# The attention products of a cross-attention and FFN kernel, contracted over 77 or over 128 rows

## The chip, the cores and the metric

The kernel runs on all 8 cores of one Trainium2 chip, each on its own 1,024 of the 8,192 rows of the input, with no exchange between them. The time is that of the slowest core, in microseconds on the device. TensorE, VectorE, ScalarE, GpSimd and SyncE are written PE, DVE, ACT, POOL and SP in the profile; each runs its own list of instructions in order, and semaphores order them against each other.

## The reference

The input x is 4 x 2048 x 512 (float32), the context 4 x 77 x 512, the mask 4 x 2048 x 77.

```
n   = layernorm(x)
q   = n Wq^T + bq ; k = ctx Wk^T + bk ; v = ctx Wv^T + bv
a   = softmax(where(mask == 0, -inf, q k^T / sqrt(512)))      # 77 wide
x   = x + (a v) Wo^T + bo
h   = gelu( bq32(layernorm(x)) bq32(w_fc)^T + b_fc )          # 512 -> 2048
out = x + bq32(h) bq32(w_proj)^T + b_proj                     # 2048 -> 512
```

bq32 rounds each run of 32 values to a common exponent with 3 bits of mantissa.

## The kernel before, in words

A core's 1,024 rows are two groups of four tiles of 128 rows. The weights of the query side are folded into the keys (`keys`), and the weights Wo and the bias bo into the values (`values`), so that the attention of a tile is three steps: scores of 77 columns from the turned tile (`scores`, line 817), a softmax (`scores_out`, `exps`, `probs_scale`), and a product of the turned probabilities with the values, 77 rows by 512 columns in float32 (`attend`, line 860).

The steps that the change touches, in their order:

- `values` (lines 797 to 806) on TensorE makes the 77x512 values in the bank `proj_ps`: four chunks of 128 rows (line 802), then a product of one row that adds bo (line 804). ScalarE moves them to `vals` in `values_out` (line 529).
- `probs_turned` (line 832) turns the probabilities of two tiles in `proj_ps`, 128 columns by 77; ScalarE moves them to `probsT` in `probs_out` (line 524). There are four such pairs.
- `attn_seed` (line 539) writes the tile of x into the bank, and `attend` (line 860) adds the product on top, one for each of the eight tiles. A float32 product stands as two instructions in the trace. `attn_out` (line 544) moves the result to `x1`, from which the second layernorm (`ln2_bn`, line 1211) starts.
- GpSimd's `prepare` (lines 407 to 424) fills the constants before its first real work, `w_scale` of the first quarter of w_fc (line 340).

Beside the attention, VectorE reduces and rounds the FFN's weights (lines 1079, 1104, 1114), and TensorE turns them (line 747). Then follow the FFN's products (lines 886 and 926). All orders are written out by hand, one list for each engine (lines 608 to 729 for ScalarE, 931 to 1053 for TensorE, 1236 to 1324 for VectorE, 426 to 452 for GpSimd); the loads go through SyncE's queue in a fixed order (lines 297 to 330). A wait stands where a step needs it and is passed as soon as the semaphore has reached its count. `idle` (line 837) is a product whose result is overwritten; it marks banks as written and keeps TensorE at work.

Of the kernel before, what the change touches and what calls it, by code (L numbers as in the profile page):

```python
# [7 lines left out]
ACT = mybir.ActivationFunctionType  # L8
AX = mybir.AxisListType
F32 = mybir.dt.float32  # L10
# [4 lines left out]
P = 128  # L15
E = 512
HID = 2048
B, S, S2 = 4, 2048, 77
CORES = 8
CORE_ROWS = B * S // CORES  # L20
TILES = 4
GROUPS = CORE_ROWS // (TILES * P)
# [81 lines left out]
def tile_of(T):  # L104
    return T // TILES, T % TILES


def xattn_ffn(nc, x, mask, ctxT, WkT, WqN, WvT, WoT, bq, bk, bv, bo, w_fc, b_fc, w_proj, b_proj, out):
    with ExitStack() as ctx:
        def sb(name, shape, dt):  # L110
            return ctx.enter_context(nc.sbuf_tensor(name, shape, dt))

        def ps(name, shape, dt):
            return ctx.enter_context(nc.psum_tensor(name, shape, dt))

        def sem(name):
            return ctx.enter_context(nc.semaphore(name))
# [21 lines left out]
        vT = sb("vT", [P, KC, S2], F32)  # L139
        keysT = sb("keysT", [P, KC, S2], F32)  # L140
        key_bias = sb("key_bias", [P, S2], F32)
        vals = sb("vals", [S2, E], F32)
        xin = [sb(f"xin{g}", [P, TILES, E], F32) for g in range(GROUPS)]
        mask_in = [sb(f"mask_in{g}", [P, TILES * S2], I32) for g in range(GROUPS)]
        mask_add = [sb(f"mask_add{g}", [P, TILES, S2], F32) for g in range(GROUPS)]
# [5 lines left out]
        nmax = sb("nmax", [P, ALL_TILES], F32)  # L151
        ssum = sb("ssum", [P, ALL_TILES], F32)
        rsum = sb("rsum", [P, ALL_TILES], F32)
        probsT = [sb(f"probsT{g}", [S2, TILES * P], F32) for g in range(GROUPS)]
        x1 = [sb(f"x1_{g}", [P, TILES, E], F32) for g in range(GROUPS)]
        bn2 = sb("bn2", [P, ALL_TILES, 6], F32)
        mv2 = sb("mv2", [P, ALL_TILES, 2], F32)
# [27 lines left out]
        proj_ps = ps("proj_ps", [P, E], F32)  # L185
# [14 lines left out]
        mask_loaded = [sem(f"mask_loaded{g}") for g in range(GROUPS)]  # L200
        primed, job_done, job_out, keys_centred = (sem(n) for n in ("primed", "job_done", "job_out", "keys_centred"))
        vals_done, vals_ready = sem("vals_done"), sem("vals_ready")
        mask_step, mask_ready = sem("mask_step"), sem("mask_ready")
        ln1_stats, ln1_mv, ln1_var, rstd1_ready = (sem(n) for n in ("ln1_stats", "ln1_mv", "ln1_var", "rstd1_ready"))
        sc_done, sc_ready = sem("sc_done"), sem("sc_ready")
# [127 lines left out]
        def _(pool):  # L333
# [73 lines left out]
            def prepare():  # L407

                nc.gpsimd.memset(ident[:, :], 0.0).then_inc(zero_ready, 1)
                pool.wait_ge(zero_ready, 1)  # L410
                nc.gpsimd.affine_select(out=ident[:, :], in_=ident[:, :], compare_op=ALU.not_equal, fill=1.0,
                                        base=0, pattern=[[-1, P]], channel_multiplier=1).then_inc(ident_ready, 1)
                nc.gpsimd.memset(minus_mean[:, :], -1.0 / E).then_inc(mean_ready, 1)
                nc.gpsimd.memset(bproj_rest[:, :], 0.0).then_inc(rest_zeroed, 1)
                nc.gpsimd.memset(unscale_rows[:, :], 1.0 / UNSCALE).then_inc(rest_zeroed, 1)
                nc.gpsimd.memset(bproj_part[:, :], 0.0).then_inc(rest_zeroed, 1)
                nc.gpsimd.memset(bands[:, :], -1.0).then_inc(band_step, 1)
                pool.wait_ge(band_step, 1)
                nc.gpsimd.affine_select(out=bands[:, :], in_=bands[:, :], compare_op=ALU.is_ge, fill=0.0,
                                        base=1920, pattern=[[-16, 248]], channel_multiplier=1).then_inc(band_step, 1)  # L420
                pool.wait_ge(band_step, 2)
                nc.gpsimd.affine_select(out=bands[:, :], in_=bands[:, :], compare_op=ALU.is_ge, fill=0.0,
                                        base=15 - 1920, pattern=[[16, 248]], channel_multiplier=-1).then_inc(bands_ready, 1)
                pool.wait_ge(const_ready, 1)

            prepare()
            for n in range(0, 3):
                w_scale("wfc", n)
# [26 lines left out]
        def _(act):  # L455
# [65 lines left out]
            def probs_out(n):  # L521
                g, t = tile_of(2 * n)
                act.wait_ge(pt_done, n + 1)
                nc.scalar.activation(probsT[g][:, t * P:(t + 2) * P], proj_ps[0:S2, t * P:(t + 2) * P], ACT.Copy)\
                    .then_inc(probs_ready, 1)

            def values_out():
                act.wait_ge(vals_done, 1)
                nc.scalar.activation(vals[:, :], proj_ps[0:S2, :], ACT.Copy).then_inc(vals_ready, 1)

            def attn_seed(g, t):

# [94 lines left out]
            attn_seed(0, 0)  # L627
            turn_away("wfc", 2, 0)
            values_out()
            probs_out(0)  # L630
            cut_bias(0)
            attn_seed(0, 1)
# [3 lines left out]
            attn_seed(0, 2)  # L636
            cut_bias(1)
            probs_out(1)
            job_away("xT1", 1)
            attn_seed(0, 3)  # L640
# [12 lines left out]
            turn_away("x", 0, 0)  # L653
            attn_seed(1, 0)
            probs_out(2)
            exps(3)
            seed(0, 1)
# [712 lines left out]
```

## Time and profile before

| | us |
|---|---|
| three runs | 148.19, 148.5, 158.74; median 148.5 |
| profiled execution, its own time | 147.81 |
| its slowest core (core 1), first to last instruction | 146.1 |
| spans of cores 0 to 7 | 144.2, 146.1, 144.7, 145.5, 144.4, 143.0, 145.2, 145.1 |
| mean granted clock of cores 0 to 7 | 0.998, 0.976, 0.961, 0.988, 0.998, 0.976, 0.973, 0.997 |
| busy on core 1 | PE 123.3, DVE 111.6, ACT 91.4, POOL 41.7 |

"Granted clock" is the share of TensorE's full 2.4 GHz that it was given; 0.50 is its 1.2 GHz level. Busy time overlaps between engines, and matmuls overlap each other in their pipeline, so a busy share says little about what decides. The chain of waits follows the work that ended last back from the end; a stretch view gives each engine's busy time, the granted clock and the DMA's share between two times.

### The profile page before, as it was taken

How to read it: one execution, taken by the hardware profiler on the slowest of the kernel's cores; microseconds unless marked ns; L12 is line 12 of the kernel's file. 1: busy time of each engine (PE TensorE's matmuls, PEld its weight loads, DVE VectorE, ACT ScalarE, POOL GpSimd, SP SyncE). 2: the span in 40 equal slices, each digit the busy share in tenths (PEclk: the TensorE clock that was granted, in tenths of full speed). 3: DMA queues.
4: the chain of work that ended last, by engine and by line, in shares of the span. 5: the costliest groups of instructions: out<-in, count | busy, mean ns of one | idle time of the engine just before them, and what ended most of it. 6: DMA issues, size and time to landing. Idle time of an engine off the chain costs nothing.

```text
span 146.1 us, 2012 instructions; the slowest of 8 cores (143.0 to 146.1 us)
## 1 busy us (share of the span) xinstructions
PE 123.3 (84%) x741; PEld 71.4 (49%) x741; DVE 111.6 (76%) x129; ACT 91.4 (63%) x142; POOL 41.7 (29%) x63
## 2 busy tenths in 40 slices
PE   0089598799998899779478989999998999999990
PEld 0034397699824378644135435544444444445440
DVE  0127766997899697899999999999999769994000
ACT  0000072608276659999999999999998295606611
POOL 7001102023775367333205022038024420200000
PEclk9999999999999569999999999999999999999999
DMA  1999999999999868000000160000793599749211
GB/s 16 236 273 291 344 354 241 280 338 339 234 365 335 289 208 296 16 4 0 0 0 0 35 117 0 4 0 0 153 90 67 108 218 195 153 78 215 80 72 72
DMA packets 23057, 22.34 MB, mean 153 GB/s; under 512 B 16388, under 2 KB 16772, under 8 KB 22408
## 3 DMA queue, kind: packets, MB, share of 16 engines
q1 hardware_dynamic: 23048, 22.22, 56.5%
q8 instruction: 6, 0.10, 0.3%
q14 instruction: 3, 0.02, 0.1%
HBM read 16.22 MB, written 2.10 MB: 125 GB/s over the span
## 4 chain that ended last, share of the span: by engine, by line
DVE 36%; PE 35%; DMA 14%; issue 6%; SPq 3%; POOL 3%; ACT 1%; DVEq 0%
DVE q_raw L1104 10%; DMA w_in<-in_w_fc 10%; PE proj_ps L926 8%; PE attn_ps L926 8%; DVE q_val L1114 6%; DVE h_top L1120 5%; PE fc_ps L886 5%; DVE h_val L1127 5%; DVE q_top L1079 4%; DMA hqT<-h_val 4%; PE attn_ps L817 2%; PE proj_ps L802 2%; PE turn_ps L747 2%; PE fc_ps L778 2%; PE proj_ps L860 2%
## 5 line engine op out<-in xcount | busy, mean ns | idle before, releaser
L886 PE MATMUL fc_ps<-wfcT,xqT 128*128 128x512 bf16 x128 | 29.8, 379 | 3.0 <-ACT fc_ps L582 2.6
L886 PEld LDWEIGHTS fc_ps<-wfcT,xqT 128*128 128x128 bf16 x128 | 12.0, 97 | 19.5 <-issue 5.7
L1104 DVE SCALAR_TENSOR_TENSOR q_raw<-w_in,q_mid 128x2048 bf16<-128x2048 f32 x8 | 18.3, 2282 | 2.7 <-POOL q_mid L342 2.7
L594 ACT ACTIVATE hid<-fc_ps 128x1024 f32<-128x1024 f32 x16 | 16.4, 1024 | 4.0 <-PE fc_ps L886 4.0
L1127 DVE SCALAR_TENSOR_TENSOR h_val<-hid,h_val 128x2048 bf16<-128x2048 f32 x7 | 16.0, 2287 | 2.7 <-POOL h_val L355 2.7
L1079 DVE TENSOR_REDUCE q_top<-w_in 128x64 f32<-128x2048 f32 x7 | 15.9, 2279 | 2.0 <-DMA w_in<-in_w_fc 2.0
L582 ACT ACTIVATE fc_ps<-bfc 128x1024 f32<-128x1024 f32 x16 | 16.5, 1032 | 0.2
L926 PE MATMUL proj_ps<-wpT,hqT 128*128 128x512 bf16 x68 | 16.2, 379 | 0.4 <-DMA hqT<-h_val 0.4
L837 PE MATMUL attn_ps<-identb 128*128 128x512 bf16 x26 | 8.6, 491 | 8.8 <-DVE identb L1234 7.7
L1120 DVE TENSOR_REDUCE h_top<-hid 128x64 f32<-128x2048 f32 x7 | 15.9, 2278 | 0.0
L926 PE MATMUL attn_ps<-wpT,hqT 128*128 128x512 bf16 x68 | 15.5, 379 | 0.0
L747 PE MATMUL turn_ps<-identb,q_val 128*128 128x128 bf16 x160 | 12.7, 224 | 1.7 <-ACT wfcT L502 1.1
L353 POOL TENSOR_SCALAR h_pow<-h_top 128x64 f32<-128x64 int16 x7 | 6.9, 980 | 24.5 <-DVE h_top L1120 20.8
L747 PEld LDWEIGHTS turn_ps<-identb,q_val 128*128 128x128 bf16 x160 | 10.8, 102 | 5.1 <-DVE q_val L1114 3.0
L1114 DVE TENSOR_TENSOR q_val<-q_raw,q_mid 128x2048 bf16<-128x2048 bf16 (+1 forms) x12 | 12.7, 1057 | 0.4
L463 ACT ACT_TABLE_LOAD x1 | 1.3, 1283 | 18.2 <-PE fc_ps L794 18.2
L340 POOL TENSOR_SCALAR q_pow<-q_top 128x64 f32<-128x64 int16 x8 | 3.5, 443 | 25.0 <-DVE q_top L1079 14.3
L1167 DVE BATCH_NORM_STATS2 bn<-xin 128x6 f32<-128x512 f32 x8 | 5.4, 686 | 6.9 <-DMA xin<-in_x 6.7
L926 PEld LDWEIGHTS attn_ps<-wpT,hqT 128*128 128x128 bf16 x68 | 6.6, 98 | 7.6
L926 PEld LDWEIGHTS proj_ps<-wpT,hqT 128*128 128x128 bf16 x68 | 6.5, 98 | 7.7 <-DMA hqT<-h_val 0.7
L837 PEld LDWEIGHTS attn_ps<-identb 128*128 128x128 bf16 x26 | 3.0, 120 | 13.6 <-DVE identb L1234 7.7
L817 PE MATMUL attn_ps<-keysT,hid 128*128 128x77 f32 x64 | 8.1, 275 | 0.0
(104 smaller groups left out, 212.6 us busy)
## 6 DMA issues: line engine op xcount, KB each, us to landing
w_in<-in_w_proj SPq DMA_DIRECT2D x4, 1024.0 KB, 14.8
w_in<-in_w_fc SPq DMA_DIRECT2D x3, 1024.0 KB, 18.0
xin<-in_x SPq DMA_DIRECT2D x4, 512.0 KB, 17.7
out<-x SPq DMA_DIRECT2D x8, 256.0 KB, 3.6
w_in<-in_w_fc SPq DMA_DIRECT2D x4, 256.0 KB, 8.6
hid<-in_WkT SPq DMA_DIRECT2D x1, 1024.0 KB, 11.9
x<-in_WqN SPq DMA_DIRECT2D x1, 1024.0 KB, 16.7
x<-in_WvT SPq DMA_DIRECT2D x1, 1024.0 KB, 19.1
```

The source lines that it names most:

```text
L582: nc.scalar.activation(fc_ps[u][:, :], bfc[:, u * HALF:(u + 1) * HALF], ACT.Copy, scale=1.0 / UNSCALE)\
L594: nc.scalar.activation(hid[T % HID_RING][:, u * HALF:(u + 1) * HALF], fc_ps[u][:, :], ACT.Gelu, scale=UNSCALE).then_inc(staged, 1)
L747: mm = nc.tensor.transpose(turn_ps[k % 2][:, j * P:(j + 1) * P], src[:, col:col + P], identb[:, :])
L817: mm = nc.tensor.matmul(attn_ps[:, t * S2:(t + 1) * S2], xT[g][:, t, c, :], keysT[:, c, :], start=(c == 0), stop=(c == KC - 1))
L837: return nc.tensor.matmul(bank[:, :], identb[:, :], identb[:, :].rearrange("p (o n) -> p o n", o=1).broadcast_to([P, E // P, P]), start=Tr ...
L886: mm = nc.tensor.matmul(fc_ps[u][:, j * E:(j + 1) * E], xqT[:, T, c, :], wfcT[:, c, cols], start=False, stop=(c == KC - 1), skip_group_che ...
L926: mm = nc.tensor.matmul(bank[:, :], hqT[:, T % HQT_RING, c, :], wpT[:, c, :], start=False, stop=(c == HC), skip_group_check=True)
L1079: nc.vector.tensor_reduce(q_top[:, slot, :], w_in[:, w % W_RING, :].rearrange("p (b j) -> p b j", j=BLK), AX.X, ALU.max, apply_absolute_va ...
L1104: nc.vector.scalar_tensor_tensor(out=q_raw[:, 0:blocks * BLK].rearrange("p (b j) -> p b j", j=BLK), in0=src, scalar=SHRINK, in1=mid[:, :, ...
L1114: nc.vector.tensor_tensor(q_val[:, slot, 0:blocks * BLK].rearrange(shape, j=BLK // 2, w=2), q_raw[:, 0:blocks * BLK].rearrange(shape, j=BL ...
L1120: nc.vector.tensor_reduce(h_top[:, n % 2, :], hid[n % HID_RING].rearrange("p (b j) -> p b j", j=BLK), AX.X, ALU.max, apply_absolute_value= ...
L1127: nc.vector.scalar_tensor_tensor(out=h_val[:, n % H_RING, 0:WIDE].rearrange("p (b j) -> p b j", j=BLK), in0=hid[n % HID_RING].rearrange("p ...
```

## The change

The values and the turned probabilities get buffers of 128 rows in place of 77. GpSimd fills the three buffers with zeros once, at the end of its preparation. ScalarE writes the first 77 rows as before, behind one more wait, and the products of `attend` read whole buffers, so that they contract over 128 rows, of which 51 are zero. The text of `attend` does not change.

```diff
-        vals = sb("vals", [S2, E], F32)
+        vals = sb("vals", [P, E], F32)
...
-        probsT = [sb(f"probsT{g}", [S2, TILES * P], F32) for g in range(GROUPS)]
+        probsT = [sb(f"probsT{g}", [P, TILES * P], F32) for g in range(GROUPS)]
...
+        unused_zeroed = sem("unused_zeroed")
...
                                         base=15 - 1920, pattern=[[16, 248]], channel_multiplier=-1).then_inc(bands_ready, 1)
+                for zeroed in (vals, *probsT):
+                    nc.gpsimd.memset(zeroed[:, :], 0.0).then_inc(unused_zeroed, 1)
                 pool.wait_ge(const_ready, 1)
...
             def probs_out(n):
                 g, t = tile_of(2 * n)
                 act.wait_ge(pt_done, n + 1)
-                nc.scalar.activation(probsT[g][:, t * P:(t + 2) * P], proj_ps[0:S2, t * P:(t + 2) * P], ACT.Copy)\
+                act.wait_ge(unused_zeroed, 1 + GROUPS)
+                nc.scalar.activation(probsT[g][0:S2, t * P:(t + 2) * P], proj_ps[0:S2, t * P:(t + 2) * P], ACT.Copy)\
                     .then_inc(probs_ready, 1)
 
             def values_out():
                 act.wait_ge(vals_done, 1)
-                nc.scalar.activation(vals[:, :], proj_ps[0:S2, :], ACT.Copy).then_inc(vals_ready, 1)
+                act.wait_ge(unused_zeroed, 1 + GROUPS)
+                nc.scalar.activation(vals[0:S2, :], proj_ps[0:S2, :], ACT.Copy).then_inc(vals_ready, 1)
```

## Rows read from the trace of the kernel before

**Rows 1.** Cores view: span and mean granted clock.
```profile
core 0: 144.2 us, clock 0.998
core 1: 146.1 us, clock 0.976
core 2: 144.7 us, clock 0.961
core 3: 145.5 us, clock 0.988
...
core 6: 145.2 us, clock 0.973
core 7: 145.1 us, clock 0.997
```

**Rows 2.** Chain of waits, core 1: start us, us, what.
```profile
43.36 1.02 PE proj_ps L804 x2
...
46.36 1.20 PE attn_ps L860 x2
47.55 1.72 PE proj_ps L860 x2
```

**Rows 3.** Chain of waits, core 7.
```profile
46.47 0.86 PE attn_ps L860 x2
47.33 0.97 PE proj_ps L860 x2
```

**Rows 4.** Stretches, core 1: length, five engines' busy time, PEclk, DMA, GB/s.
```profile
46.40:46.80 0.40, 0.40 (x2) 0.00 (x0) 0.40 (x1) 0.40 (x2) 0.23 (x1) 0.94 1.12 352
46.80:47.20 0.40, 0.40 (x1) 0.15 (x1) 0.31 (x1) 0.40 (x2) 0.40 (x1) 0.50 1.05 323
```

**Rows 5.** Stretches, core 2.
```profile
44.00:46.00 2.00, 1.97 (x6) 0.85 (x5) 1.40 (x1) 1.77 (x4) 1.15 (x1) 0.69 1.02 321
```

**Rows 6.** Stretches, core 6.
```profile
44.00:46.00 2.00, 1.96 (x8) 1.07 (x7) 2.00 (x2) 2.00 (x5) 0.98 (x1) 0.82 1.04 329
```

**Rows 7.** VectorE in order of time, core 1: start us, us, instruction.
```profile
38.57 0.91 DVE L1191 SCALAR_TENSOR_TENSOR sc<-attn_ps,rstd,mask_add 128x77 f32<-128x77 f32 x4 [0.50 <-POOL mask_add L379]
...
60.31 0.91 DVE L1191 SCALAR_TENSOR_TENSOR sc<-attn_ps,rstd,mask_add 128x77 f32<-128x77 f32 x4 [0.38 <-PE attn_ps L817]
...
74.77 2.28 DVE L1120 TENSOR_REDUCE h_top<-hid 128x64 f32<-128x2048 f32 x1
```

**Rows 8.** VectorE in order of time, core 7.
```profile
38.69 0.91 DVE L1191 SCALAR_TENSOR_TENSOR sc<-attn_ps,rstd,mask_add 128x77 f32<-128x77 f32 x4 [0.44 <-POOL mask_add L379]
...
58.52 0.90 DVE L1191 SCALAR_TENSOR_TENSOR sc<-attn_ps,rstd,mask_add 128x77 f32<-128x77 f32 x4
```

**Rows 9.** VectorE in order of time, core 3.
```profile
58.15 0.90 DVE L1191 SCALAR_TENSOR_TENSOR sc<-attn_ps,rstd,mask_add 128x77 f32<-128x77 f32 x4
...
72.59 2.28 DVE L1120 TENSOR_REDUCE h_top<-hid 128x64 f32<-128x2048 f32 x1
```

**Rows 10.** Stretches, core 3.
```profile
72.00:74.00 2.00, 2.00 (x5) 0.91 (x4) 2.00 (x2) 1.95 (x3) 0.00 (x0) 0.50 0.00 0
```

**Rows 11.** Line 860, core 7: duration ns min/median/max, first and last start.
```profile
L860 PE MATMUL attn_ps<-vals,probsT x8: 590/592/595, 46.3 to 78.6; 77*128 77x512 f32 x8
```

**Rows 12.** Line 802, core 7.
```profile
L802 PE MATMUL proj_ps<-hqT,vT x8: 592/592/592, 39.9 to 42.9; 128*77 128x512 f32 x8
```

**Rows 13.** GpSimd in order of time, core 1.
```profile
1.51 0.52 POOL L414 MEMSET bproj_rest<- 128x512 f32 x1
...
3.42 0.39 POOL L422 TENSOR_SCALAR_AFFINE_SELECT bands<-bands 128x248 bf16<-128x248 bf16 x1
...
14.22 0.44 POOL L340 TENSOR_SCALAR q_pow<-q_top 128x64 f32<-128x64 int16 x1 [10.41 <-DVE q_top L1060]
```

**Rows 14.** Lines 508 and 1188, core 1: waits issued by themselves, ns.
```profile
L508 ACTq EVENT_SEMAPHORE  x1: 17/17/17, 45.5 to 45.5; - x1
...
L1188 DVEq EVENT_SEMAPHORE  x4: 50/50/50, 38.5 to 60.3; - x4
```
## The prediction

> **What bounds the kernel now.** I read four views, in this order. First the spans and granted clocks of the eight cores [rows 1]: the time is that of the slowest, here core 1 with 146.1 us. Its execution took 147.81 us, so 1.7 us lie around the span; the median of the three runs shown is 148.5 us and the lowest 148.19, so the profiled execution is 0.4 to 0.7 us quicker than a usual one. Sums below start from 147.81.
>
> Second the chain of waits. In the stretch that the change touches it runs through TensorE: the values product, its last member (one row of bias, 1.02 us), ScalarE's eviction, the turned probabilities, then the attention products of line 860 [rows 2]. From the second block of scores (line 1191) on it runs through VectorE, and at the end through TensorE again. So the eight products that the change touches lie where TensorE decides, at least the first pair.
>
> Third the same place on a core that lost nothing. Core 7 runs the first pair in 0.86 and 0.97 us [rows 3], core 1 in 1.20 and 1.72 [rows 2]. What differs is the clock: on core 1 it is 0.94 in the slice 46.40 to 46.80 and 0.50 in the next [rows 4], so it fell to the 1.2 GHz level at about 46.76 (0.06 x 0.4 us / 0.5 before the slice's end), 0.4 us after the first product began by the chain. Cores 2 and 6 show the same fall at 44.76 (0.31 x 2 / 0.5 = 1.24 us before 46) and 45.28 (0.18 x 2 / 0.5 = 0.72 us before 46) [rows 5, 6]; the other five show none here, with the same instructions.
>
> Fourth, what a fall costs, by VectorE's rows in order of time. From the first block of scores to the second core 1 takes 60.31 - 38.57 = 21.74 us and core 7 58.52 - 38.69 = 19.83 us [rows 7, 8]. The fall therefore costs **1.9 us**, all of it on the path. From the second block to the first reduction of line 1120 core 1 takes 74.77 - 60.31 = 14.46 us with a full clock; core 3 takes 72.59 - 58.15 = 14.44 us [rows 9] although its clock is at 0.50 in 72 to 74 us [rows 10]. A fall that late costs nothing, since VectorE is the bound there.
>
> **The change, part by part.**
>
> *Sixteen product instructions (8 tiles, two each) with 128 rows in place of 77.* On core 7 those with 77 rows have a median of 592 ns, at most 595 [rows 11]; the values product has 128 rows, the same 512 columns and the same type, and takes 592 ns [rows 12]. Bounds: 0, and 16 x 3 ns. I take 0. The same holds for the weight loads, which lie beside products. What can change is how much work TensorE shows while the clock hangs in the balance; this is the only large term: 0 or 1.9 us for each core whose fall is prevented.
>
> *Three zero fills on GpSimd*, 128x512 f32 each, ahead of its wait for the constants. The equal fill of line 414 takes 0.52 us, so 3 x 0.52 = 1.6 us. GpSimd's preparation ends at 3.8 us and it then idles 10.41 us until 14.22 us [rows 13]; the fills end near 5.4 us. Cost 0. If that cover were gone, the first scale of the weights would be late by 1.6 us, and with it VectorE's first quantization and the turns behind it.
>
> *One more wait in front of five ScalarE instructions* (the eviction of the values, four of turned probabilities). The semaphore has long reached its count, so only the issue costs. Between the bounds that the trace has for a wait issued by itself, 17 ns on ScalarE and 50 ns on VectorE [rows 14], I take about 0.04 us. Two of the five are on the path (values, first probabilities, [rows 2] between the bias row and the first product): 0.03 to 0.10 us, say **+0.1**. The third opens the second pair, which on undisturbed cores lies behind VectorE, and the last two lie in stretches where VectorE is late. Queued behind each is the next ScalarE piece, which inherits 0.04 us where ScalarE is full. No DMA moves and no buffer changes its bytes per partition, since a tensor of 77 rows takes the columns of all 128 anyway.
>
> *The fall.* What ran before it on core 1: a bias product that uses one row, a gap until the eviction is done, turns of the probabilities and of x, and 0.4 us of the attention products. The change makes only that last piece fuller, 128 rows for 77. Five cores run exactly the same and don't fall, so the stretch is close to whatever decides; a small gain can tip some cores but not all. It can't tip those whose fall is due to the one-row product and the gap. Bound: no fall prevented (0) to all three prevented.
>
> Here the rule speaks against the change: the Trainium skill, TensorE: Matmul & The Clock Gate, Part 1, says that the unit that sets the clock watches how busy the engine is, and warns only of idle gaps. By that rule filling rows would prevent no fall, and the time stays at 147.81 plus the waits. The trace leans the other way: in the slice in which core 1's clock falls TensorE is busy for all of the 0.40 us [rows 4], so it is no idle stretch that the fall follows at once.
>
> The same page, on the peak-current limit, says that "all-zero or all-ones operands don't trip it", so that what flows counts and not only how many rows are used. By that, zero rows would be worth nothing here either; no run shows it yet.
>
> **The sum.** Without any fall in this place core 1 would end at 146.1 - 1.9 = 144.2 us, and core 3, which has none now, would be the last with 145.5, then core 7 with 145.1 [rows 1]. Cores 2 and 6 end at 144.7 and 145.2 with their fall and are never last. So even a complete success gains only 146.1 - 145.5 = 0.6 us: 145.5 + 1.7 + 0.1 = 147.3 us. One fall on core 0 or 1 gives 146.1 + 1.7 + 0.1 = 147.9. A fall on core 3 gives 145.5 + 1.9 + 1.7 + 0.1 = 149.2, on core 7 148.8. One execution can't say which core is hit in the next; the runs shown, from 148.19 us, fit a mixture of these cases.
>
> **Forecast (chance 0.42): falls become rarer, not gone.** 147.9 us, own range 147.3 to 148.8; 0.4% under the median, no change that can be measured.
>
> **The rivals.**
>
> *Nothing changes for the clock (0.33).* Rows don't count, or zeros don't. For it: the rule above, and that the 0.4 us are a small part of what ran. Against it: what ran before the fall is, apart from the turns and the gap, all products that fill the array partly (one row, 77 rows). Time: as before plus waits, 148.3 us (147.9 to 149.2).
>
> *The falls are gone on all cores (0.13).* For it: the only fall worked out against its product comes within the first pair, which is where rows are added. Against it: the change fills only the last 0.4 us of what ran before that fall. 147.3 us.
>
> *Slower (0.12).* The two extra waits sit exactly where TensorE idles, between the bias row and the first product; they lengthen its gap by up to 0.10 us, and more cores cross the line, the late ones among them. It decides from the point at which core 3 or 7 falls. Price 1.9 us on core 3: 149.2 us, 0.5% above the median. For it: those two are not far from the cores that fell. Against it: fuller products stand at the other end of the same stretch.
>
> **How the numbers follow.** The predicted time is the forecast's, 147.9. The range reaches from just under the complete success (147.0) to core 3's fall (149.2) and leaves out the outer half of the slower case and what no row shows. A change of 2%, about what a measurement of this kernel can tell from none, would be 145.5 or 151.5 us. No case reaches the first, since core 3 alone stands at 147.3; the second would take a second fall on the path of the latest core (149.2 + 1.9 = 151.1). So 0.02 faster, 0.94 the same, 0.04 slower.
>
> **What would show it.** The products of line 860 with 128 rows at 590 to 595 ns each at full clock; 60% more would break the first step. Three fills ending before 6 us and the first scale of the weights still at about 14.2 us; a later one breaks the second. The distance from the first to the second block of scores at 19.8 to 19.9 us on cores without a fall (0.1 more for the waits), and near 21.8 where the clock is 0.50 after the first product. Fewer than three cores with the latter supports the forecast, none the third case, three or more the first rival; one execution alone can't separate these, several must. The prediction is wrong if the span changes with every core's distance at 19.9, for then something outside this stretch moved.

## The result, and the profile after

| us | kernel before | change |
|---|---|---|
| executions of the first comparison | 148.19, 148.5, 153.74, 158.74 | 153.37, 153.9, 155.7, 155.72 |
| spans of cores 0 to 7, profiled execution | [rows 1] | 145.1, 145.4, 143.2, **154.0**, 144.6, 145.8, 144.9, 142.8 |

The change came out slower, by a ratio of 1.036 (95% interval 1.027 to 1.045), where 147.9 us and no measurable change had been forecast. This ratio leaves out executions held for disturbed, and so sets 153.37 and 153.9 us against 148.19 and 148.5 us, the two shortest of the kernel before; by the medians of all four the change stands at 154.8 against 151.12 us. The experiments show what that means.

The profiled execution of the change took 155.72 us. Its cores:

```profile
core 2: 143.2 us, clock 0.988
core 3: 154.0 us, clock 0.931
core 4: 144.6 us, clock 0.974
core 5: 145.8 us, clock 0.977
core 6: 144.9 us, clock 0.988
core 7: 142.8 us, clock 0.988
```

One core has all of the loss, and the other seven lie where those of [rows 1] lay without a fall. So the question is what core 3 did, not what the kernel does. Its chain of waits (start us, us, what):

```profile
7.06 16.23 DMA x<-in_WqN
23.29 0.04 issue
23.33 7.05 PE fc_ps L787 x32
...
32.90 3.44 PE fc_ps L799 x16
...
37.19 3.43 PE attn_ps L822 x16
40.62 1.71 PE fc_ps L783 x8
...
52.60 1.02 PE proj_ps L809 x2
53.62 0.02 issue
53.64 0.60 ACT vals L534
...
55.60 0.86 PE attn_ps L865 x2
56.46 0.97 PE proj_ps L865 x2
```

(Lines moved by up to 5: 787 is the keys' product, 865 the attention product.) The attention products are at full speed, 0.86 and 0.97 us as in [rows 3]. The loss is made 30 us earlier. The keys' 32 products take 7.05 us; core 0 of the same execution needs 3.80:

```profile
23.33 7.03 PE L787 MATMUL fc_ps<-kT,x 128*128 128x77 f32 x32 [1.67 <-DMA x<-in_WqN]
```

```profile
21.38 3.80 PE L787 MATMUL fc_ps<-kT,x 128*128 128x77 f32 x32 [0.92 <-DMA x<-in_WqN]
```

The bracket is the idle time of TensorE ahead of the keys, while the folded query weights come in: 1.67 us on core 3, 0.92 on core 0. The stretch view of core 3 shows the clock (length; busy time of PE, PEld, DVE, ACT, POOL; granted clock; DMA; GB/s):

```profile
20.00:22.00 2.00, 1.66 (x15) 1.42 (x14) 2.00 (x1) 1.02 (x4) 0.00 (x0) 1.00 0.91 265
22.00:24.00 2.00, 0.67 (x4) 0.67 (x4) 0.71 (x2) 0.29 (x1) 1.09 (x2) 0.86 0.94 311
24.00:26.00 2.00, 2.00 (x11) 2.00 (x11) 1.97 (x2) 0.00 (x0) 0.00 (x0) 0.50 1.07 419
...
42.00:44.00 2.00, 2.00 (x12) 2.00 (x11) 0.00 (x0) 1.64 (x4) 1.75 (x4) 0.52 0.95 252
44.00:46.00 2.00, 2.00 (x20) 2.00 (x20) 0.00 (x0) 1.45 (x3) 0.28 (x1) 1.00 0.83 287
```

The clock falls to its 1.2 GHz level at 23.4 us, just as the keys begin, and returns at 43.9 us, although TensorE is busy in all but 0.67 us of those 20 (it waits for ScalarE once, ahead of the second turn of w_fc). The first scores arrive late, and VectorE shows what is lost (core 3, then core 7):

```profile
47.61 0.92 DVE L1196 SCALAR_TENSOR_TENSOR sc<-attn_ps,rstd,mask_add 128x77 f32<-128x77 f32 x4 [5.73 <-PE attn_ps L822]
...
67.52 0.90 DVE L1196 SCALAR_TENSOR_TENSOR sc<-attn_ps,rstd,mask_add 128x77 f32<-128x77 f32 x4
```

```profile
36.45 0.91 DVE L1196 SCALAR_TENSOR_TENSOR sc<-attn_ps,rstd,mask_add 128x77 f32<-128x77 f32 x4 [1.29 <-POOL mask_add L380]
...
56.28 0.90 DVE L1196 SCALAR_TENSOR_TENSOR sc<-attn_ps,rstd,mask_add 128x77 f32<-128x77 f32 x4
```

Core 3 stands 9 to 11 us behind the others at its first scores and stays so. From there to the second block it takes 67.52 - 47.61 = 19.91 us, core 7 19.83: the undisturbed distance of [rows 8]. In this execution no core has the 21.7 us of [rows 7] (seven have 19.76 to 19.94 us, core 4 has 20.26 without a fall, and why stays open); the fall at the first attention products, three of eight cores before, is on none. I call the fall ahead of the keys the **early fall** from here on.

The parts of the change in the trace are shown next: the attention products on core 7 by their line (durations min/median/max in ns), the added wait there, the chain of waits of core 7 at the eviction, and GpSimd in order of time on core 3.

```profile
L865 PE MATMUL attn_ps<-vals,probsT x8: 592/592/592, 44.1 to 76.9; 128*128 128x512 f32 x8
```

```profile
L533 ACTq EVENT_SEMAPHORE  x1: 17/17/17, 38.1 to 38.1; - x1
```

```profile
42.26 0.02 issue
42.29 0.60 ACT vals L534
```

```profile
3.75 0.52 POOL L426 MEMSET vals<- 128x512 f32 x1
4.21 0.99 POOL L426 MEMSET probsT<- 128x512 f32 x2
13.99 0.44 POOL L341 TENSOR_SCALAR q_pow<-q_top 128x64 f32<-128x64 int16 x1 [8.79 <-DVE q_top L1065]
```

The products take 592 ns with 128 rows as with 77 [rows 11]. The fills end at 5.2 us, and the first scale starts at 13.99 us, as before [rows 13]. The added wait takes 17 ns at 38.1 us, 4 us before the eviction is due, so the eviction still follows TensorE by 0.02 us: the wait costs nothing on the path there. The four waits of `probs_out` take 17 ns each too.

### The profile page after: what moved, and what is told of

The parts are those of the page before. It is cut to its first block, busy times and chain, and to the rows that moved or that the text cites. A ratio compares the mean times of both kernels' runs of the same rounds, so it can differ in the third digit from the quotient of the medians.

```text
span 154.0 us, 2020 instructions; the slowest of 8 cores (142.8 to 154.0 us)
## 1 busy us (share of the span) xinstructions
PE 129.1 (84%) x741; PEld 78.7 (51%) x741; DVE 111.6 (72%) x129; ACT 91.6 (60%) x142; POOL 41.6 (27%) x66
## 4 chain that ended last, share of the span: by engine, by line
PE 41%; DVE 31%; DMA 14%; issue 5%; SPq 4%; ACT 2%; DVEq 0%
DMA x<-in_WqN 11%; DVE q_raw L1109 8%; PE proj_ps L931 7%; PE attn_ps L931 7%; PE fc_ps L799 5%; DVE h_top L1125 5%; PE fc_ps L787 5%; DVE q_val L1119 5%; PE fc_ps L891 4%; DVE h_val L1132 4%; DMA hqT<-h_val 4%; PE attn_ps L822 3%; PE proj_ps L807 2%; PE turn_ps L752 2%; DVE q_top L1079 2%
## 5 line engine op out<-in xcount | busy, mean ns | idle before, releaser
L842 PE MATMUL attn_ps<-identb 128*128 128x512 bf16 x26 | 7.9, 462 | 11.3 <-DVE identb L1239 9.6
L752 PE MATMUL turn_ps<-identb,q_val 128*128 128x128 bf16 x160 | 13.5, 233 | 1.3 <-ACT wfcT L505 0.7
L752 PEld LDWEIGHTS turn_ps<-identb,q_val 128*128 128x128 bf16 x160 | 11.5, 107 | 4.8 <-issue 1.8
L822 PE MATMUL attn_ps<-keysT,hid 128*128 128x77 f32 x64 | 9.8, 310 | 0.0
```

The costliest lines, as they stand in the source:

```text
L752: mm = nc.tensor.transpose(turn_ps[k % 2][:, j * P:(j + 1) * P], src[:, col:col + P], identb[:, :])
L822: mm = nc.tensor.matmul(attn_ps[:, t * S2:(t + 1) * S2], xT[g][:, t, c, :], keysT[:, c, :], start=(c == 0), stop=(c == KC - 1))
L842: return nc.tensor.matmul(bank[:, :], identb[:, :], identb[:, :].rearrange("p (o n) -> p o n", o=1).broadcast_to([P, E // P, P]), start=Tr ...
```

## The experiments

Theory A: the early fall is a draw that both kernels take, and the change has no part in it. Theory B: something of the change brings it. Beside them stood the prediction's own question, whether 128 rows hold the clock at the first attention products. An early fall is counted where a core's mean clock is under 0.945 and its span over 149.9 us. Only a profile shows when the clock fell; of the 13 profiled cores on which it fell at the keys, this rule finds 12 (not core 7 of e7, where the fall lasted 6.8 us), and it takes in no other. Each timed kernel ran 6 to 12 times on one chip with the kernel before beside it; there were four chips.

**e1 and e9: the change again, no edit.**

> The changed kernel once more, beside the kernel before. In the profiled execution of the change one core of eight (core 3) had its clock at 1.2 GHz from 23.4 to 43.9 us, long before the first attention product, and ended at 154.0 us; the other seven ended at 142.8 to 145.8. Theory A (the early fall is a draw that the kernel before takes too, and the change has no part in it): about half of the executions of either kernel hold such a core; where none does, about 147.5 us for the change and 148.2 for the kernel before; the ratio of the medians comes out anywhere from 0.97 to 1.04. Theory B (something of the change brings the early fall): nearly every execution of the change again holds one and takes 153 to 156 us, and fewer of the kernel before do. At the first attention products the clock falls on no or one core of eight by the theory that fuller rows hold it up, and on about three if rows don't count.

> The change once more, for the count of early falls (a core with a clock under 0.945 and a span over 150 us). So far 57 of 328 cores of the kernel before (17%) and 15 of 80 of the change (19%). If the change has no part in the early fall, 10 to 26 of 96 cores again, an early fall in 8 to 12 of 12 executions, and about the share that the kernel before has in the same job; the medians differ by less than 3 us either way. If the change brings it, over a third of the cores.

Medians 160.13 us (152.56 to 161.5) and 155.99 us (149.03 to 159.27); the kernel before beside them 156.21 (150.69 to 162.38) and 156.34 (149.54 to 160.91). Early falls: 10 and 8 of 48 cores. They are in 11 of these 12 executions of the change, more than the half that I had expected of e1, but in 19 of the 22 of the kernel before too. All comparisons together (the spans of the cores were not kept for the four timed executions of the kernel before in the first comparison, so its column goes without them):

| | cores with an early fall | executions with one | median of all | mean span of the other cores |
|---|---|---|---|---|
| kernel before | 100 of 504 (20%) | 53 of 63 | 156.13 us | 145.85 us (+-0.14) |
| change | 23 of 128 (18%) | 15 of 16 | 155.71 us | 145.39 us (+-0.22) |

The rate is the same, and so are the medians. Eight cores at a fifth each leave 0.8^8 = 17% of executions without an early fall. By their times, the first three runs of the kernel before held two such, and its profiled execution was a third; the change's four held none. Theory B fails. Of the two kernels' cores without an early fall, those of the change end 0.46 us sooner; on the two chips of e1 and e9 alone, where both kernels ran side by side, 0.37 us (+-0.33).

**e2: fills and waits, products of 77 rows.**

```diff
-                nc.tensor.matmul(..., probsT[g][:, t * P:(t + 1) * P], vals[:, :],
+                nc.tensor.matmul(..., probsT[g][0:S2, t * P:(t + 1) * P], vals[0:S2, :],
```

> Buffers of 128 rows, zero fills and waits as in the change, but the attention products read 77 rows again. Nothing else that the change does stands ahead of the early fall at 23 us but the three fills, so theory B with the fills as the cause wants 153 to 156 us here too. Theory A wants the same mixture as for the kernel before: about 148.3 us in the executions without an early fall. At the first attention products about three cores of eight fall again, each 1.9 us longer from the first block of scores to the second, if it was the 128 rows that held the clock.

153.86 us median (147.93 to 157.44), an early fall on 7 of 48 cores, in four of six executions: neither more nor less than the kernel before. Of the six profiled cores without an early fall, two fall at the first attention products (distance between the scores 21.76 and 23.43 us).

**e3 and e4: six products ahead of the keys, on the kernel before and on the change; e10 and e11 are the same again.**

```diff
+            def bridge(products):
+                for _ in range(products):
+                    idle(attn_ps)
...
             job("xT0", 1)
+            bridge(6)
             job("keys", 0)
```

> The kernel before with six products of 128x512 bf16 (some 1.3 us) between the turn of the second tile of x and the keys, where TensorE waits 0.65 to 1.7 us for the folded query weights; their result is overwritten. If the early fall comes from that gap (both theories allow it), no core has an early fall any more, and all executions come out at 147.5 to 149.5 us. If it comes from something else, executions of 153 us and more stay as frequent as in the kernel before. The products may cost up to 0.7 us where the query weights are early.

> The change with the same six products. With the early fall out of the way this and the kernel before with the six products show what the change itself is worth: 0.2 to 0.9 us quicker than that kernel if 128 rows prevent the fall at the first attention products, equal to it or 0.1 us slower if they don't, over 3 us slower if the change has a cost of its own that isn't the early fall. In the trace no core falls at the first attention products (against about three of eight).

> The kernel before with six products ahead of the keys, for the comparison free of early falls. First time: 149.24 us, mean core span 145.9. Expected 149.0 to 149.5 us, and one to three of eight cores with a fall at the first attention products in the trace.

> The change with the same six products. First time: 148.79 us. If 128 rows prevent most falls at the first attention products, 0.2 to 0.6 us under the kernel before with six products in the same job, and no or one core of eight with such a fall; if the first difference was chance, within 0.1 us of it.

| | before, bridged | change, bridged |
|---|---|---|
| first | 149.24 us (148.2 to 151.08) | 148.79 us (148.23 to 149.57) |
| again | 149.35 us (148.33 to 149.72) | 148.9 us (147.99 to 149.85) |
| cores with an early fall | 0 of 96 | 0 of 96 |

1.3 us of thrown-away products take 7 us off the median of the kernel before. That settles where the early fall comes from: the gap ahead of the keys. With it out of the way the change is 0.45 us quicker by the medians both times, -0.41 us (+-0.55) by the means of twelve against twelve. The size fits the forecast, but the interval reaches zero, so the gain is not shown.

The trace of e10 holds three cores with a fall at the first attention products. Core 4 in stretches, then its two blocks of scores:

```profile
44.00:46.00 2.00, 1.97 (x9) 1.07 (x8) 2.00 (x1) 1.77 (x4) 0.73 (x1) 0.86 0.93 236
46.00:48.00 2.00, 1.97 (x3) 0.36 (x2) 1.56 (x3) 0.80 (x2) 1.52 (x3) 0.50 1.02 324
```

```profile
37.27 0.91 DVE L1197 SCALAR_TENSOR_TENSOR sc<-attn_ps,rstd,mask_add 128x77 f32<-128x77 f32 x4 [0.45 <-POOL mask_add L379]
...
59.01 0.91 DVE L1197 SCALAR_TENSOR_TENSOR sc<-attn_ps,rstd,mask_add 128x77 f32<-128x77 f32 x4 [0.37 <-PE attn_ps L817]
```

21.74 us between them, as in [rows 7]. Core 4 of e11 between the same times (its first attention product starts at 45.86 us, that of e10's core 4 at 44.89):

```profile
44.00:46.00 2.00, 1.28 (x9) 1.01 (x9) 1.44 (x2) 1.39 (x3) 0.67 (x2) 1.00 1.05 382
46.00:48.00 2.00, 1.84 (x5) 0.35 (x3) 2.00 (x3) 1.79 (x5) 1.61 (x2) 1.00 1.03 359
```

**e7: a wider gap.** The turn of x's second tile moves from ahead of the keys to behind them.

```diff
-            job("xT0", 1)
             job("keys", 0)
+            job("xT0", 1)
             turn("wfc", 0, 1)
```

(the list `JOBS` and ScalarE's list likewise)

> The kernel before with the turn of x's second tile moved from ahead of the keys to behind them, on TensorE and ScalarE: nothing is added, but TensorE's wait for the folded query weights gets 0.44 us longer. In four profiles of kernels without the six products this wait was 1.64 to 1.74 us on the four cores with an early fall and 0.27 to 1.62 us on the 28 without. If the length of the gap decides, the cores with 1.2 us and more in those profiles (11 of 32) would now fall: early falls on about a third of the cores, so in nearly every execution, against one core in five or six for the kernel before; median 157 to 162 us. If the early fall is a draw that has nothing to do with this gap, the share stays at one core in five or six.

33 of 56 cores with an early fall, in all seven executions; 156.56 us median (154.06 to 162.01). Spans of the profiled execution, and the keys on cores 1, 3 and 5:

```profile
core 4: 154.8 us, clock 0.923
core 5: 143.6 us, clock 0.997
```

```profile
21.96 7.11 PE L782 MATMUL fc_ps<-kT,x 128*128 128x77 f32 x32 [2.42 <-DMA x<-in_WqN]
```

```profile
21.30 5.21 PE L782 MATMUL fc_ps<-kT,x 128*128 128x77 f32 x32 [1.13 <-DMA x<-in_WqN]
```

```profile
20.92 3.79 PE L782 MATMUL fc_ps<-kT,x 128*128 128x77 f32 x32 [0.82 <-DMA x<-in_WqN]
```

The gap decides, but not its length alone. In the five profiles with the original order (kernel before, change, e1, e2, e9) six of 40 cores have an early fall, with gaps of 1.43, 1.62, 1.64, 1.65, 1.67 and 1.74 us; of the 34 others three have gaps as long (1.49, 1.54, 1.62), all the rest shorter ones or none. Here 1.13 us was enough, with the turn moved away from ahead of the gap. More cores fell than the third I had expected, and the median lies just under the 157 to 162 us expected. The order of the work also changed, so it stays open whether the longer gap or the missing turn ahead of it did more.

**e8: two products in place of six, on the change.** `bridge(2)`.

> The change with two products (0.43 us) ahead of the keys in place of six. By the length of the gap a wait up to 1.74 us becomes 1.3 us at most, and no core has an early fall; only a core whose query weights come still later could have one. 148.3 to 149.0 us, at or 0.3 us under the change with six, since the products no longer delay the cores whose weights come early. If single idle stretches don't decide but how much work there is on the whole, two products leave part of the early falls.

149.39 us median of twelve (148.39 to 157.02); one core of 96 still has an early fall (155.3 us). I had expected none, and 148.3 to 149.0 us. Two products are nearly enough, and no quicker than six (148.79 and 148.9 us, on other chips).

**e5 and e6: both gaps filled, 77 and 128 rows; e15 and e16 the same again.** Beside the bridge, three products in the wait for the values' eviction:

```diff
+            def fill(products):
+                pe.wait_ge(job_out, outs_through(JOB["xT1", 0] - JOB_BANKS))
+                for _ in range(products):
+                    idle(job_banks[JOB["xT1", 0] % JOB_BANKS])
...
             values()
+            fill(3)
             probs_turned(0)
```

> The kernel before (77 rows) with the six products ahead of the keys and three more of 128x512 bf16 (0.65 us) in the 0.68 us in which TensorE waits for the values' eviction, into a bank that the turn of x overwrites next. If the fall at the first attention products is decided by how thinly TensorE works in the stretch before it, filling this gap prevents it as 128 rows do: no core of eight falls between 44 and 54 us, and the median comes to that of the change with six products (148.5 to 149 us) or up to 0.3 us under it. If it is the 77 rows themselves that matter, one to three cores of eight still fall there, at 1.9 us each, and the median stays near 149.2 us.

> The change (128 rows) with both fillings. No early fall and no fall at the first attention products by either theory; 148.3 to 149 us, equal to the kernel before with both fillings within 0.3 us if rows only matter through the clock. If the change costs something else, it is slower than that kernel by more than 0.3 us.

> The kernel before (77 rows) with both gaps filled; 148.58 us the first time. Again 148.1 to 148.9 us.

> The change with both gaps filled; 148.89 us the first time. If the change has a cost of its own, again 0.4 to 0.8 us over the kernel before with both gaps filled; if the first difference was chance, within 0.3 us of it.

Medians 148.58 and 148.46 us with 77 rows, 148.89 and 148.24 with 128. No fall at the first attention products on any of the 32 profiled cores. The first pair looked like a cost of the change's own, +0.56 us (+-0.41) without one execution of 161.41 us; the second gave -0.44 (+-0.86) without one of 161.91 us, both together +0.25 (+-0.40). No cost of its own is shown. In the execution of 161.41 us, and in that of 161.91 us of e16, the four cores of one die ran at a reduced clock (four at 0.85 to 0.87 in e16, two at 0.85 and two at 0.94 and 0.95 in e5); three and four of these cores meet the rule for an early fall, although the gap ahead of the keys was filled. No trace shows these executions, and their cause stays open.

**e12: the bias product with 128 rows, of which 127 are zero; the attention products keep 77.** The edit is made on the bridged kernel before; e14 is the same again, and e13 has the same two edits on the change.

```diff
-        bo_row = sb("bo_row", [1, E], F32)
+        bo_row = sb("bo_row", [P, E], F32)        # zero-filled by GpSimd, row 0 loaded after that
...
-                mm = nc.tensor.matmul(proj_ps[0:S2, :], ident[0:1, 0:1].broadcast_to([1, S2]), bo_row[:, :],
+                mm = nc.tensor.matmul(proj_ps[0:S2, :], ident[:, 0:1].broadcast_to([P, S2]), bo_row[:, :],
```

> The kernel before with six products ahead of the keys; the attention products keep their 77 rows, but the product that adds bo reads 128 rows, of which 127 are zero, in place of one. It stands ahead of the same gap. If rows of zeros count as work for the clock, this prevents the fall at the first attention products as well as the change does: no or one core of eight, 148.6 to 149.0 us. If zeros don't count and the change's gain was chance or another effect, it equals the kernel before with six products: 149.0 to 149.5 us, one to three cores of eight.

> The kernel before with six products ahead of the keys and the bias product of 128 rows, as the other half of the pair; 148.47 us the first time. Again 148.2 to 148.8 us, and no or one core of eight with a fall at the first attention products, if zero rows count as work for the clock.

> The change with six products ahead of the keys and the bias product of 128 rows, 127 of them zero. If fuller rows only work through the clock and the bias product alone already holds it, this equals the kernel before with the same two edits, within 0.3 us: 148.2 to 148.8 us. If the change has a cost of its own, 0.4 to 0.8 us over it, about 149.1 us.

Medians 148.47 and 148.78 us, and 148.62 on the change (-0.30 us +-0.88 against e14: the same). e12 against e10, which ran on the same chip: -0.76 us (+-0.67). Twelve against the twelve of the bridged kernel before, on three chips: -0.59 us (+-0.59). The product before (e10, core 1, durations min/median/max) and now (busy us, mean ns of one):

```profile
L804 PE MATMUL proj_ps<-bo_row,ident x2: 588/618/649, 42.3 to 42.7; 1*77 1x512 f32 x2
```

```profile
L807 PE MATMUL proj_ps<-bo_row,ident 128*77 128x512 f32 x2 | 1.0, 592 | 0.0
```

No fall at the first attention products on 24 profiled cores. On core 4 of e14 the clock fell earlier, at 41.0 us, in a wait of 2.35 us for the scores' step on VectorE, ahead of the values' products and of the edit:

```profile
41.75 0.61 PE L840 MATMUL attn_ps<-identb 128*128 128x512 bf16 x1 [2.35 <-DVE sc L1200]
```

The bias product's two instructions take 1.02 us together where they took 1.08, the wait for the eviction behind them stays 0.68 us, and the loading of bo, which now waits for the zeros (filled by 4.4 us), is still issued at 20 to 23 us. So TensorE is no busier, only rows of zeros were added, and the fall at this place is gone. By these counts rows matter here beside busy time, and rows of zeros count. How rows of zeros compare with rows of data was not tested.

**The falls at the first attention products**, profiled cores without an early fall:

| | cores | falls | length | later falls, from 57 to 62 us |
|---|---|---|---|---|
| 77 rows (before, e2, e3, e10) | 30 | 9 | 6.8 us (6), 10.2 us (3) | 5 cores |
| 128 rows (after, e1, e4, e8, e9, e11) | 44 | 3 | 3.4 us (3) | 24 cores |
| 77 rows, bias product of 128 (e12, e14) | 16 | 0 | | 10 cores |
| 77 rows, gap filled (e5, e15) | 16 | 0 | | 5 cores |

By Fisher's test 9 of 30 against 3 of 44 has a probability of 0.01, and 9 of 30 against 0 of 16 of 0.02; both are the chance of such a difference if the kernels did not differ, and take the cores of one execution as independent. Without core 4 of e14, whose clock fell before it came here, it is 0 of 15, and the probability is the same. The three falls that remain are shorter too, with 21.05 to 21.31 us between the scores in place of 21.7 to 23.6.

The last column shows that the change does not simply hold the clock. Falls that start 57 to 62 us into the span are on 24 of 44 cores with 128 rows and on 5 of 30 with 77 (probability 0.001). Core 5 of the change, then core 7 of the kernel before, which has none:

```profile
58.00:60.00 2.00, 0.73 (x5) 0.50 (x6) 2.00 (x9) 1.60 (x4) 0.37 (x1) 0.69 0.02 4
60.00:62.00 2.00, 2.00 (x11) 1.13 (x10) 1.97 (x3) 1.66 (x5) 1.14 (x2) 0.50 0.00 0
```

```profile
58.00:60.00 2.00, 0.52 (x7) 0.46 (x8) 2.00 (x9) 1.60 (x3) 0.58 (x1) 1.00 0.06 23
60.00:62.00 2.00, 1.39 (x14) 0.66 (x12) 1.97 (x3) 2.00 (x7) 1.01 (x2) 1.00 0.00 0
```

Counted over both places, 14 of 30 cores and 25 of 44 have a fall: no difference. What changes is where it comes. The 29 cores of these two groups with a later fall take 87.45 us from the second block of scores to the end, the 45 others 86.59, where a fall at the first attention products costs 1.2 to 3.7 us. Whether the rows bring the later falls, or whether a fall that is put off comes there, stays open, and no edit tested their price.

## Why the prediction was wrong

- *What bounds the kernel* held for the profiled execution but not for the kernel. The median of executions was taken as 148.5 us, from three runs; the three terms were then built round a state that only one execution in six is in. The usual one is 156 us, bound by a core with an early fall, which 20% of cores have. The run of 158.74 us stood in the table, 10 us over the others, and no case of mine gives such a time: that was the sign, and it was passed over. This is the step that failed. The sum "149.2 + 1.9 = 151.1" as the worst end took it that the clock can only fall where this profile shows it.
- *The range and the chances* failed with it. A case "one core falls while it waits for weights, by a draw" would have put 152 to 162 us into the range for either sign. A verdict of slower or faster by over 2% was open for any change at all, this one included.
- *Products at no cost*: right, 592 ns. *Fills at no cost*: right.
- *Waits*: +0.1 us forecast; at the values' eviction 0 measured. The wait for the fills is issued ahead of the wait that decides and is passed 4 us before it.
- *The fall's price of 1.9 us* and its place on the path: right; seen again in e2 and e10, and 3.6 to 3.7 us where it lasts 10.2 us (e2, e3, e10).
- *A late fall costs nothing*: not borne out. The distance to the first reduction of line 1120 [rows 9] ends at 72.59 us, 1.3 us into core 3's fall, which lasts from 71.3 to 74.8 us, so it cannot show what the rest of that fall costs. Over all profiled cores without an early fall, the 54 that fall between 69 and 75 us and not from 57 to 62 take 86.73 us from the second block of scores to the end, the 22 with neither 86.36. The sum has no term for the falls from 57 to 62 us at all, although core 5 of the kernel before has one, at 58.9 us.
- *Falls rarer, not gone*: right at the first attention products, from 9 of 30 to 3 of 44 cores; counted up to 62 us they are not rarer. *Gain*: the forecast lies 0.4 us under the case of no effect (148.3 us) and 0.6 under the median; measured are 0.41 (+-0.55) us with the early fall out of the way, which reaches zero, and 0.46 us in the mean span of the cores without one.
- *The rule weighed against the change.* The Trainium skill, TensorE: Matmul & The Clock Gate, Part 1, has the clock follow how busy the engine is. At the first attention products this case does not bear that out as the whole story: with TensorE no busier, rows of zeros in a product of one row took the falls from 9 of 30 cores to 0 of 16. By that rule no fall there would have been prevented, and the forecast rightly did not go by it. Ahead of the keys the trace agrees in kind: the same part of the page warns that idle gaps between bursts lower the clock, and the early fall needs the gap. The gaps here, 1.43 to 1.74 us, are shorter than those that the page warns of; the measurement decides. The sentence on zero operands that the prediction quotes speaks of the peak-current limiter, and the worth of nothing that it drew from it for zero rows was not seen.
- *The slower rival*, more falls at the first attention products, was not seen. What made the measured ratio was the early fall's draw, and so luck: over all comparisons the medians are 155.71 and 156.13 us, the same.

What stays open: which part of the work after an early fall ends it (it lasted 7 to 31 us in the profiles), why the wait for the query weights is over 1.4 us on some cores of an execution and not on others, and what brings the falls from 57 to 62 us.

## What to carry to other kernels

When the time is that of the slowest of eight cores, an event that strikes one core in five strikes five executions in six; count events by core and read the outlier run before the median. Look at every wait of TensorE, not only at the one on the chain of this profile, and try filling it (the keys behind this one are products of 77 columns; whether that matters was not tested): 1.3 us of thrown-away products were worth 7 us here, and the version with the bridge and a full bias product beats both kernels (148.5 to 148.8 us against 156). A product that reads few rows can be padded with zero rows at no time on TensorE, and here that took away the fall just behind it. Then look for where the clock falls next: with 128 rows it fell as often as before, but later and, by the spans, at a lower price.

## What the runs showed of the hardware

- The clock stayed at 1.2 GHz for 20.5 us on core 3 of the change, with TensorE busy for nearly all of it in products of 77 columns and turns; the same instructions on the other seven cores run at 2.4 GHz.
- Waits of TensorE of 1.43 to 1.74 us were followed by a fall to 1.2 GHz on six of nine cores, and filling them with six products left none on 192 cores by the rule of the count.
- Rows of zeros in a product of 1.0 us (two instructions of 592 ns) took the falls just behind it from 9 of 30 cores to 0 of 16. Falls from 57 to 62 us became more frequent, 10 of 16 against 5 of 30.
- A wait on a semaphore that is already satisfied takes 17 ns on ScalarE and can be passed while the engine has nothing else to do.
